# Expert blocks in a graph-attention and mixture-of-experts kernel: one half after the other, without interleaved pairs at the end

### Which function is being tuned?

```python
# x: 4096 x 512, adj: 4096 x 4096
q = layernorm(x) @ Wq.T + bq;  k = key @ Wk.T + bk;  v = value @ Wv.T + bv
s = (q @ k.T) / sqrt(4096) * adj
s = where(abs(s) < 1e-5, -1e9, s)
x = x + (softmax(s) @ v) @ Wm.T + bm
y = layernorm(x)
gate = softmax(y @ Wg + bg)                # 8 experts
keep the two largest gates of each row, divided by their sum
x = x + sum over the two experts e of gate_e * (y @ We[e].T + be[e])
```

### What was edited?

The first half's 39 blocks all come first, then the second half's 39. Before, the first 33 of each half came so, and the remaining six of each alternated. The number of blocks, their contents and the operations of each stay. Lines that use `lead` (the first `LEAD` steps) and `rest` follow: SyncE issues the loads of all of `lead`, then `pad_regions(1)` (the zero rows of the second half's table), and then the loads of `rest`.

```diff
-    LEAD, PAIRS = 33, 6
+    LEAD, PAIRS = 39, 0
     AT_ONCE = 3
     OF_HALF = [0] * LEAD + [1] * LEAD + [0, 1] * PAIRS
```

### What did one profiled run look like?

One profiled execution on the slowest core, in us unless ns is written; L12 is line 12 of the kernel. 1 busy time (PEld: TensorE's weight loads), 2 busy tenths in 40 slices (PEclk: granted clock), 3 DMA queues, 4 the chain that ended last, 5 costly groups with the idle time before them and its releaser, 6 DMA issues.

```text
span 1802.0 us, 33037 instructions
## 1 busy us (share of the span) xinstructions
PE 1767.0 (98%) x8614; PEld 820.4 (46%) x8614; DVE 1173.9 (65%) x3161; ACT 724.2 (40%) x1406; POOL 253.8 (14%) x285
## 2 busy tenths in 40 slices
PE   8999999999999999999999999999999999899996
PEld 3444444444444444444444444444444444344553
DVE  6888766666666666666666766666666666363542
ACT  4444444444444434434444343333333344123432
POOL 2000000101000000000011000000000000145565
PEclk9999999999999999999999999999999999999998
DMA  6455456677777777667676687777777778999997
GB/s 211 164 187 187 158 133 149 152 169 167 165 163 167 167 163 167 158 162 166 155 164 145 166 192 179 182 170 173 171 178 177 169 182 256 213 230 256 192 165 100
DMA packets 479308, 313.95 MB, mean 174 GB/s; under 512 B 366481, under 2 KB 382865, under 8 KB 479250
## 3 DMA queue, kind: packets, MB, share of 16 engines
q1 hardware_dynamic: 441650, 249.76, 58.0%
q0 software_dynamic: 16864, 38.35, 10.8%
q10 hardware_dynamic: 20736, 25.18, 4.8%
HBM read 151.10 MB, written 76.37 MB: 126 GB/s over the span
## 4 chain that ended last, share of the span: by engine, by line
PE 91%; DMA 3%; issue 3%; DVE 1%; POOL 1%; ACT 1%; SPq 0%; POOLq 0%; DVEq 0%; ACTq 0%
PE ps L1557 18%; PE ps L1559 18%; PE ps L1558 18%; PE ps L1670 11%; PE ps L1671 11%; PE ps L1672 11%; DMA work<-work 1%; DMA out<-val_region,tok_ids 1%; PE ps L1744 1%; PE ps L1614 1%; DMA work<-q_scratch 0%; DMA turned_rows<-work 0%; DVE work L1173 0%; PE ps L1680 0%; POOL out L723 0%
## 5 line engine op out<-in xcount | busy, mean ns | idle before, releaser
L1557 PE MATMUL ps<-key_region,work 128*128 128x512 f16 (+1 forms) x1220 | 462.4, 379 | 0.5 <-DMA work<-q_scratch 0.5
L1558 PE MATMUL ps<-key_region,work 128*128 128x512 f16 (+1 forms) x1220 | 462.4, 379 | 0.0
L1559 PE MATMUL ps<-key_region,work 128*128 128x512 f16 (+1 forms) x1220 | 462.4, 379 | 0.0
L1670 PE MATMUL ps<-val_region,work 128*128 128x512 f16 x1024 | 388.6, 379 | 12.1 <-DMA work<-work 10.2
L865 ACT ACTIVATE work<-work 128x512 f32<-128x512 f32 x256 | 161.3, 630 | 567.0 <-DVE work L1173 566.5
L1671 PE MATMUL ps<-val_region,work 128*128 128x512 f16 x1024 | 388.7, 380 | 0.0
L1672 PE MATMUL ps<-val_region,work 128*128 128x512 f16 x1024 | 388.5, 379 | 0.0
L1173 DVE SCALAR_TENSOR_TENSOR work<-ps,r_cur,work 128x512 f32<-128x512 f32 x256 | 191.8, 749 | 151.2 <-PE ps L1559 137.2
L1195 DVE TENSOR_TENSOR work<-work 128x512 f16<-128x512 f32 x256 | 176.4, 690 | 75.9 <-ACT work L878 75.8
L873 ACT ACTIVATE work<-work,exp_bias 128x512 f32<-128x512 f32 x256 | 181.4, 709 | 72.0 <-DVE exp_bias L1191 55.4
L1183 DVE CUSTOM_DVE_ANT_0 work<-work 128x512 f32<-128x512 f32 x256 | 177.3, 693 | 49.5 <-DVE work L1180 47.7
(11 more groups left out here) (208 smaller groups left out, 1673.7 us busy)
## 6 DMA issues: line engine op xcount, KB each, us to landing
work<-in_adj SPq DMA_DIRECT2D x256, 256.0 KB, 3.0
turned_rows<-work SPq DMA_DIRECT2D x33, 256.0 KB
work<-in_valueT SPq DMA_DIRECT2D x8, 1024.0 KB, 6.7
work<-in_x SPq DMA_DIRECT2D x8, 1024.0 KB, 5.3
work<-in_keyT SPq DMA_DIRECT2D x8, 1024.0 KB, 5.4
q_scratch<-work SPq DMA_DIRECT2D x8, 1024.0 KB, 5.1
work<-q_scratch SPq DMA_DIRECT2D x32, 256.0 KB, 2.8
work<-in_x SPq DMA_DIRECT2D x32, 256.0 KB, 3.1
```

The lines of the kernel that those rows point to most:

```text
L1557: nc.tensor.matmul(bank, st[0], mv[0], start=(k == 0), stop=False)
L1558: nc.tensor.matmul(bank, st[0], mv[1], start=False, stop=False)
L1559: last = nc.tensor.matmul(bank, st[1], mv[0], start=False, stop=(k == n - 1))
L1670: nc.tensor.matmul(bank, st[0], mv[0], start=first, stop=False)
```

### How fast was the old version?

| | |
|---|---|
| median of 3 runs | 1799.22 us (1797.73 to 1799.41) |
| profiled execution, span | 1802.0 us |
| TensorE matmul busy | 1767.0 us (98%) |
| VectorE, ScalarE, GpSimd busy | 1173.9, 724.2, 253.8 us |
| mean granted TensorE clock | 0.995 |
| scatter-adds of blocks on GpSimd (line 786) | 78, 120.8 us busy, 1549 ns mean |

### What happened to the run time?

New time over old: 1.0044, so close to no change.

The changed kernel took 1808.88 us, median of six runs (1804.34 to 1810.76), beside 1799.32 us for the kernel before (six runs, 1797.73 to 1800.69): a ratio of 1.0044, with a 95% interval of 1.0029 to 1.0059. The ratios in this document are estimates over the runs of both kernels and not the quotients of the medians given beside them, which here lie 9.6 us apart. The kernel is slower by 8 to 10 us, where a gain of 4 us was forecast.

A forecast was written before the change was run, and what follows sets the result against it. TensorE bounds the kernel until its last blocks, then GpSimd's scatter-add chain sets the end. The last add starting at 1788.7 to 1790 instead of 1793.84 gains 3.8 to 5.1 of 1799.2 us: 1795.0 us, range 1791 to 1803.

The forecast's parts named there:

- The end with the pairs: Kernel's end: pairs drag the first half's serial adds, 5.2 us a link, past TensorE's end; 3.8 to 5.1 us to gain.
- Some seven links that delay GpSimd by about 14 us, held by 16 buffers: Middle, after the change: spare blocks' waiting adds delay GpSimd about 14 us, five blocks, which 16 result buffers hold.
- TensorE's end, which the forecast had ruled out: Last blocks: TensorE ends near 1787 and the order cannot move that.
- The 30 blocks that win it back: After the middle: 30 blocks win back GpSimd's delay of about 14 us.
- The switch of halves: Between the halves: possible cost, as loads move later; needed 15.5 us later, so the slack of 9 us less landing stays.
- The forecast's estimate for the second half's loads, 1654: Switch of halves: the second half's loads move from 1638.98 to about 1654.
- the way to slower that the forecast named: Switch of halves: turned loads take 5 us each, loads come at 1669, TensorE idles some 9 us, 1804 us; slower 0.20.

### Why was the prediction wrong?

**The main cause.** The change made the kernel 0.44% slower (ratio 1.0044; medians 1808.88 us beside 1799.32) because the first half's last four adds, each of which waits for the landing of the one before it, were moved to a place where nothing stands between them. In the trace they start 8.49, 6.31, 6.33 and 6.05 us apart, while GpSimd was already 20.5 us behind (counted from the start of ScalarE's gate of a block to the start of its add). At block 40, counted from 0, it was 38.75 us behind. Buffers were then not free when VectorE needed them, TensorE waited for VectorE, and the rest of the backlog was still there at the end. With dummy rows of their own for the first half's three spare blocks, which takes the wait away from three of the four links, the changed order took 1800.42 us beside 1800.58 of before, ratio 0.9998 (0.9987 to 1.0009), where the changed kernel itself took 1811.39 us beside the same 1800.58. With pairs of both halves put in the middle, between the two halves, it took 1800.45 us (ratio 1.0008, 0.9994 to 1.0022). Both end like the changed kernel, with blocks of the second half alone.

**Where the time lies.** From the gate of block 0 to that of block 77, the last, 218.9 us pass in the changed kernel's first trace and 216.8 in the second trace of before, 2.2 us more; 1.63 us of it is idle time of TensorE between 1700 and 1740 us. The last add starts 7.5 us after its gate instead of 2.3: another 5.1 us. Together that is 7.3 us. The spans of these two executions are only 5.6 us apart (1804.6 and 1799.0), because the first gate comes 2.6 us earlier in that of the changed kernel (1569.30 and 1571.87); from 1556 to 1570 us, ahead of that gate, the granted clock was 1.00 there and 0.88 in that trace of before. In the second trace of the changed kernel, from a longer run (1812.17 us), the blocks take 8.1 us more: 5.4 us of it at the wait for the second half's first load, where TensorE stood idle for 3.3 us and the granted clock was 0.91 on average from 1660 to 1680. How much of the spread of the changed kernel's runs (1803.05 to 1812.20 us) comes from that wait stays open.

**The end with the pairs, forecast to cost 3.8 to 5.1 us: the step that failed first.** The forecast read from one trace that the first half's serial adds drag the end past TensorE's; there the last add starts 6.1 us after its gate. That trace had a span of 1802.0 us. In a second one of the same kernel, with 1799.0 us, the last add starts 2.3 us after its gate. What the forecast had before it speaks against a cost: a link of the chain took 5.2 to 5.6 us in the first trace, and a pair occupies TensorE for 2.59 + 3.03 = 5.62 us. Adds of one half come 5.62 us apart, so a serial chain keeps pace there. In the first trace GpSimd was already 5.1 us behind at block 69, ahead of those links: the 6.1 us were the remainder of a larger backlog, not the price of the pairs. There was next to nothing to gain, and putting the pairs in the middle gained nothing.

**Some seven links that delay GpSimd by about 14 us, held by 16 buffers: a mis-sized term.** The links that waited are five, four of the first half and one of the second, and cost 6.0 to 8.5 us each in the middle, not 5.2. An add that was alone there took 5.2 to 5.4 us to land, where those of the chain at the end of before took 4.4 to 4.9; each link has 0.8 to 0.9 us of GpSimd's own on top. Loads of the second half were under way in the middle, but no run tried whether they are the reason. Together the links added 18 us. The larger error was the starting point: the forecast reckoned with no backlog, though the first trace of before shows the add of block 33 starting 21.6 us after its gate. In both kernels GpSimd is 19 to 20 us behind from block 8 on. At 38.75 us the buffers no longer held. VectorE reads row ids two blocks ahead, so it waits for the add of 14 blocks before (idle 2.39 and 4.25 us, released by an add), and TensorE waits for VectorE. So the order did move TensorE's end, which the forecast had ruled out: by 2.2 us against its first block. At 28.5 us, with three links freed, TensorE did not wait at all.

**The 30 blocks that win it back: right in kind, too small.** In 37 blocks GpSimd won back 38.75 - 7.46 = 31.3 us, 0.85 us a block. A backlog of 28.5 us was nearly emptied in the same number of blocks (3.9 us left at block 77), so by estimate 14 us would have been won back. 38.75 us could not be.

**The switch of halves.** The forecast's estimate for the second half's loads, 1654, was met in the first trace (1653.82), and TensorE did not wait for them. In the other execution they came at 1660.67 and TensorE stood idle for 3.31 us. That is the way to slower that the forecast named, at a third of the size given. It is not what sets the median: the same loads without the chain cost nothing in theirs. Why they come late in some executions stays open.

**Why the adds must wait.** The Trainium skill, "DMA: Bandwidth & Descriptors", Rules for kernel authors, says that an accumulating DMA reads its destination and writes it later with nothing held in between, so that another add to the same bytes has to wait for its semaphore. The kernel keeps to it, and the trace agrees in form: each of the serial adds starts only after the landing of the one before. No run here leaves the wait out for rows that are shared. The same page's Anatomy of one DMA (SWDGE path) gives 2.0 us + bytes / 436e3 for a DMA, which by estimate is 2.6 us for 256 KB. The measurement decides: an add took 4.4 to 4.9 us from issue to landing near the end of the second trace of before (1772 to 1790 us), and 5.2 to 5.4 us alone in the middle of the changed kernel.

### What carries over to other kernels?

A serial chain on a side engine costs nothing where its links are no longer than the spacing of the work beside it (here 5.2 to 5.6 us beside 5.62); look for a place with that spacing before moving it out of sight. Before reckoning that buffers will absorb a delay, subtract the start of each consumer from that of its producer along the trace: the backlog that is already there counts first, and a reader that runs ahead shortens the buffers. A few microseconds at the end of one trace may belong to that execution: compare its span with the median, or take a second trace.

### What did the runs show of the hardware?

Writes at the very start were not free. With 1.5 MB more of zeros written to dummy rows by GpSimd's queue beside the first weight loads (eight writes of 256 KB where there were eight of 64 KB), TensorE was busy 3 us less in the first 60 us, and the kernel of before took 0.18% longer (ratio 1.0018, 1.0008 to 1.0028) although its end had become no longer. The changed order with the spare blocks' own rows went the same way: ratio 1.0030 to before with the extra zeros, 0.9998 without them.

The landing of an add is not one number, and the DMA share does not tell it. The same 256 KB scatter-add took 4.42 us from issue to landing as one of the last adds of before, with a DMA share of 0.78 and 104 GB/s in the window from 1785 to 1790 us. In the middle of the changed kernel, three serial adds, each alone, took 5.42, 5.44 and 5.17 us, with a share of 0.72 and 151 GB/s from 1686 to 1705. Which of the other traffic makes the difference was not tried.

The chain that ended last has these pieces (start, us to landing), the first of the second trace of before, the others of the changed kernel's first trace:

```profile
1785.78 4.42 DMA out<-val_region,tok_ids
...
1686.71 5.42 DMA out<-val_region,tok_ids
...
1693.02 5.44 DMA out<-val_region,tok_ids
...
1699.35 5.17 DMA out<-val_region,tok_ids
```
